# A recurrence's last steps by token halves, and value's low part moved ahead of the bonus product

## The edit

The seventh step's (d = 6) receptance products, on GpSimd, are made in two halves of 128 tokens, and TensorE's sums of them too, each in front of the last step's sums of the same half. The states of the last step are written to PSUM bank 2 and no longer to SBUF. On VectorE the low part of value's second half comes ahead of `ruk(0)`, which moves behind step 3; on TensorE `sum_ruk(0)` moves behind `project_gate(0)`.

```diff
     def times(t, n):
-        return t.unsqueeze(1).broadcast_to([P, n, T])
+        return t.unsqueeze(1).broadcast_to([P, n, t.shape[-1]])
...
+        def half_products_with_r(d, half):
+            tokens = HALVES[half]
+            pool.wait_ge(S["state_ready"], d + 1)
+            nc.gpsimd.tensor_tensor(rs[:, rows_of(d), tokens], times(r[:, CT - 1, tokens], width(d)),
+                                    s[:, d % RING, :, tokens], ALU.mult).then_inc(S["rs_by_pool"], 1)
...
-        for d in range(3, NS - 1):
+        for d in range(3, NS - 2):
             products_with_r(d)
+        for half in range(2):
+            half_products_with_r(NS - 2, half)
...
             if d == NS - 1:
+                states = banks[2][:, 0:T]
                 for half, tokens in enumerate(HALVES):
...
         v_low(0)
-        BETWEEN = {1: [lambda: gate_difference(0), lambda: gate_difference(1)], 2: [lambda: ruk(0), lambda: v_low(1)],
-                   4: [lambda: own_part(0), lambda: ruk(1)], 5: [lambda: own_part(1)]}
+        BETWEEN = {1: [lambda: gate_difference(0), lambda: gate_difference(1)], 2: [lambda: v_low(1)],
+                   3: [lambda: ruk(0)], 4: [lambda: own_part(0), lambda: ruk(1)], 5: [lambda: own_part(1)]}
...
         def end_last(half):
...
+            u = STEPS[NS - 2][1]
+            pe.wait_ge(S["rs_by_pool"], NS - 1 + half)
+            for n in range(2):
+                nc.tensor.matmul(y[1][u * MD:(u + 1) * MD, tokens], gather[:, 2 * u + n, :], rs[:, HS + 2 * u + n, tokens],
+                                 start=False, stop=n == 1, tile_position=(0, u * MD), skip_group_check=True)
             pe.wait_ge(S["rs_by_dve"], half + 1)
...
-                   3: [lambda: sum_ruk(0), lambda: project_gate(0)],
+                   3: [lambda: project_gate(0), lambda: sum_ruk(0)],
...
-        sum_last([3])
         end_last(0)
         variance(1)
         values(1)
```

## The computation

```python
def step(s, inp):
    k_l, v_l, w_l, r_l = inp
    a = k_l[..., :, None] * v_l[..., None, :]
    out = jnp.einsum('bhs,bhst->bht', r_l, faaaa * a + s)
    s_new = a + w_l[..., None] * s
    return (s_new, out)
...
_, outs = jax.lax.scan(step, s0, seq)
y = outs.transpose(1, 0, 2, 3)
gm = jnp.mean(y, axis=-1, keepdims=True)
gv = jnp.mean((y - gm) ** 2, axis=-1, keepdims=True)
y = ((y - gm) * jax.lax.rsqrt(gv + EPS)).reshape(B, L, C) * gn_w + gn_b
x = x + y * g @ Wo.T
```

## The kernel as it stood

| what | us |
|---|---|
| median of 3 runs (lowest, highest) | 113.15 (111.67, 113.96) |
| the profiled execution's own time | 112.65 |
| its span, slowest core (core 3) | 110.9 |
| spans of the 8 cores | 109.0 to 110.9 |
| busy TensorE, VectorE, ScalarE, GpSimd | 98.9, 83.9, 71.7, 54.5 |
| the eight-step recurrence on core 3 | about 78 to 96 |

### Its profile

How to read it: one execution, slowest core, us unless ns; L and a number is a source line. 1 busy time by engine, 2 the same in 40 slices (tenths; PEclk the granted TensorE clock), 3 DMA queues, 4 the chain that set the end, 5 groups by cost and what they waited for, 6 DMA issues and landing times.

```text
span 110.9 us, 2647 instructions; the slowest of 8 cores (109.0 to 110.9 us)
## 1 busy us (share of the span) xinstructions
PE 98.9 (89%) x933; PEld 70.3 (63%) x933; DVE 83.9 (76%) x213; ACT 71.7 (65%) x225; POOL 54.5 (49%) x105
## 2 busy tenths in 40 slices
PE   5993999999999999989998699899997999888990
PEld 2451987768585776738775465787786746544970
DVE  2364495979789697997959846876799999668852
ACT  4032169897959799598999833726636739644830
POOL 0003045993755709559488920065497995430000
PEclk9999589999999999999999999999999999999998
DMA  3995679993000000000000000000000000000002
GB/s 59 192 187 155 118 219 281 307 312 126 0 0 6 0 3 0 6 0 0 0 0 9 0 6 0 0 0 0 3 0 0 0 6 0 0 0 0 0 0 95
DMA packets 2028, 5.79 MB, mean 52 GB/s; under 512 B 480, under 2 KB 1504, under 8 KB 1888
## 3 DMA queue, kind: packets, MB, share of 16 engines
q1 hardware_dynamic: 1872, 5.37, 18.2%
q10 hardware_dynamic: 144, 0.26, 0.8%
HBM read 5.37 MB, written 0.26 MB: 51 GB/s over the span
## 4 chain that ended last, share of the span: by engine, by line
PE 42%; DVE 19%; ACT 14%; issue 9%; POOL 7%; DMA 5%; SPq 2%; DVEq 0%; ACTq 0%; POOLq 0%
PE bank L843 7%; PE bank L893 7%; ACT probs L686 6%; DMA params_sb<-params_dram 5%; POOL probs L436 4%; PE bank L874 4%; DVE neg_max L523 3%; DVE s L1262 3%; PE bank L813 3%; PE bank L1740 2%; DVE a L1241 2%; PE bank L1747 2%; PE bank L1524 1%; DVE X L568 1%; POOL X L447 1%
## 5 line engine op out<-in xcount | busy, mean ns | idle before, releaser
L436 POOL TENSOR_SCALAR probs<-probs,recip 128x256 f32<-128x256 f32 x63 | 29.3, 484 | 18.4 <-DVE recip L529 18.2
L686 ACT ACTIVATE probs<-bank,neg_max 128x256 f32<-128x256 f32 x64 | 29.7, 486 | 3.6 <-DVE neg_max L523 3.4
L843 PE MATMUL bank<-cd,qq 64*128 64x256 f32 x128 | 26.8, 406 | 2.3 <-ACT qq L694 1.9
L523 DVE TENSOR_REDUCE neg_max<-bank 128x2 f32<-128x512 f32 x32 | 21.1, 680 | 2.2 <-PE bank L843 1.7
L843 PEld LDWEIGHTS bank<-cd,qq 64*128 64x128 f32 x128 | 19.0, 200 | 3.6 <-ACT qq L694 2.3
L893 PE MATMUL bank<-pT,z 128*64 128x256 f32 x128 | 16.3, 388 | 1.8 <-DVE pT L561 1.2
L686 ACT ACTIVATION_READ_ACCUMULATOR probs<-bank,neg_max 128x1 f32 x64 | 13.9, 217 | 0.0
L893 PEld LDWEIGHTS bank<-pT,z 128*64 128x64 f32 x128 | 8.1, 136 | 8.8 <-ACT pT L712 4.2
L874 PEld LDWEIGHTS bank<-ident,probs 64*128 64x128 f32 x256 | 10.4, 138 | 4.5 <-ACT probs L686 2.5
L874 PE MATMUL bank<-ident,probs 64*128 64x64 f32 x256 | 11.9, 228 | 0.5 <-POOL probs L436 0.5
L561 DVE COPY pT<-bank 128x512 f32<-128x512 f32 x16 | 10.9, 683 | 0.5 <-PE bank L874 0.5
(11 more groups left out here) (178 smaller groups left out, 175.4 us busy)
## 6 DMA issues: line engine op xcount, KB each, us to landing
params_sb<-params_dram SPq DMA_DIRECT2D x1, 3600.0 KB, 15.1
cd<-ctx_dram SPq DMA_DIRECT2D x2, 192.0 KB, 6.9
params_sb<-params_dram SPq DMA_DIRECT2D x1, 322.5 KB, 6.9
params_sb<-params_dram ACTq DMA_DIRECT2D x1, 257.0 KB, 3.8
X<-x_dram SPq DMA_DIRECT2D x2, 128.0 KB, 3.4
params_sb<-params_dram SPq DMA_DIRECT2D x1, 256.0 KB, 6.0
out_dram<-X SPq DMA_DIRECT2D x2, 128.0 KB, 1.8
cd<-ctx_dram SPq DMA_DIRECT2D x2, 64.0 KB, 5.1
```

Of the source, the lines that this page charges most:

```text
L436: nc.gpsimd.tensor_scalar(row, row, recip[:, s, n:n + 1], 1.0, ALU.mult, ALU.mult)\
L523: nc.vector.tensor_reduce(neg_max[:, s, 2 * h:2 * h + 2], shape3(scores(g, h)), mybir.AxisListType.X, ALU.max, negate=True).then_inc(max_r ...
L686: nc.scalar.activation(probs[:, s, h, q, :], scores(g, h)[:, q * C:(q + 1) * C], ACT.Exp, bias=neg_max[:, s, n:n + 1], accum_out=sums[:, s ...
L843: ins = nc.tensor.matmul(scores(g, h)[:, q * C:(q + 1) * C], qq[HALF[h], m, v, q * P:(q + 1) * P], cd[HALF[h], m, :], start=True, stop=True)
```

## A guess before measuring

One chain through VectorE, GpSimd's running-sum products and TensorE was to set the end, ScalarE just behind. Gains of 0.3 and 0.05 us less 0.2 lost took 0.15 us off 113.15: 113.0 us, range 112.1 to 114.8.

## On the chip

Change in run time: +1.3%.

The changed kernel took 113.63 us (median of 21 runs, 112.83 to 121.91) where the kernel before took 112.25 us in 21 runs next to it (111.40 to 113.96). The ratio is 1.0129, 95% interval 1.0099 to 1.0159: the kernel became slower by 1.3%, or some 1.4 us. (Runs over 1.5% above the fastest of the same kernel are left out of the ratio; of the changed kernel these are 121.91, 114.80 and 114.56 us.) The profiled execution took 114.24 us, and its slowest core, core 7, had a span of 112.5 us.

The account below looks back on a forecast made before the run.

Parts of the forecast that it names:

- VectorE waits for GpSimd when both read only SBUF: At the first bonus product (1.14 us from 83.00): it ends 0.28 us after GpSimd's gate sum, so VectorE seems to wait.
- the bonus product goes ahead of GpSimd's key product near 85.3: At the moved bonus product, both want to start there; if VectorE is first, it loses no wait there.
- The likeliest case: Whole change: 0.3 and 0.05 us gained, 0.2 us lost, so 0.15 us less than 113.15, or 113.0 us.
- The 0.65 us: On VectorE, value's second copy and the spread copy come some 0.65 us sooner.
- the other outcome: GpSimd's key product first at 85.3: bonus product waits 1.2 us, all 1.4 us later, with the passes 1.6, or 114.8 us.
- The 0.3 us to be gained if VectorE goes first: Near 85.3: about 0.3 us of the saving is left after the next such wait, if VectorE is first.
- Value's low part ahead of the product: On VectorE ahead of the bonus product: value's low part can start at 83.1 instead of 84.06.
- The tail: At the end: halves and states in PSUM gain perhaps 0.05 us; four passes moved behind first-half values lose 0.2.
- The moved passes: Seventh step's four second-half passes, moved behind values of the first half: 0.2 to 0.25 us, on the path.

## Looking back

### Why the prediction was wrong

The main cause of the measured outcome: the bonus products (receptance, `faaaa` and key, all in SBUF) now stand on VectorE where GpSimd has just begun a product of its own. They take 1.49 and 1.39 us, where the kernel before had 1.14 and 0.47 us, and everything behind comes 1.39 us later. With the reordering alone the kernel took 113.23 us, 1.0163 times the kernel before (1.0097 to 1.0229); with all of the change but the reordering it took 111.66 us, 1.0018 times (0.9988 to 1.0049). With the change whole, and GpSimd's key product held until the first bonus product is done, it took 111.76 us, 1.0021 times (0.9983 to 1.0059).

- **That VectorE waits for GpSimd when both read only SBUF** was right. The trace of before had it: the product of 1.14 us ended 0.28 us behind GpSimd's sum. With receptance taken from PSUM the first bonus product took 0.46 us inside GpSimd's key product, with the order of the changed kernel kept. The Trainium skill, page "SBUF — State Buffer", section "Who interferes with whom", states the rule: an instruction of VectorE with two SBUF inputs contends with one of GpSimd that reads SBUF, one with at most one such input, outside VectorE's 2-port modes, does not, and whoever issues first decides who is blocked. The traces agree: 1.49 us with two inputs in SBUF and 0.46 us with one.
- **That the bonus product goes ahead of GpSimd's key product near 85.3** is the step that failed. The likeliest case saw that both engines want to start there, with value's copies some 0.65 us sooner than before, and let VectorE be first. GpSimd was first, by 0.04 us (85.54 against 85.58) in the profiled core and by 0.04 to 0.06 us on all eight, and by as much with the reordering alone. The durations of the two bonus products, 1.48 or 1.49 and 1.39 or 1.40 us, are the same on all eight cores too, so this is no coin toss. The 0.65 us was the term that hid it. Taken from GpSimd's old start of 86.03 it gives 85.38 (an estimate); VectorE's old scan start of 85.10, less the 0.96 us by which value's low part comes forward, plus the 1.12 us from a scan's start to the next instruction (83.00 less 81.88), gives 85.26, so VectorE would be first by 0.1 us. But GpSimd's product came 0.78 us sooner, counted from the third scan's start, and 0.13 us more than forecast is enough to turn the order.
- **The size of the other outcome**, which the prediction named as the strongest way to the other side, was nearly right: the bonus product was to wait 1.2 us and all to come 1.4 us later, or 1.6 us with the passes that move behind the first half. It stood for some 1.03 us (1.49 less 0.46), and the delay at the end of the second bonus product was 1.39 us. That the second product would fall behind a running product as well was right too: as the next scan is late, GpSimd has run dry, and starts right when the scan ends, 0.15 us ahead of the bonus product.
- **The 0.3 us to be gained if VectorE goes first** was the right size. With GpSimd held back for the bonus product, the stretch from the first scan to the end took 0.40 us less than before, of which the rest of the change had 0.10 us (32.23, 32.63 and, without the reordering, 32.53 us).
- **Value's low part ahead of the product** brought what follows it forward by a little more than the 0.65 us of the prediction: counted from the third scan's start, the spread copy came 0.81 us sooner (2.68 us for 3.49) and GpSimd's key product 0.78 us sooner (3.37 us for 4.15). None of it was left, since VectorE stood still behind that key product.
- **The tail** (the seventh step's products and sums by halves, with four of TensorE's passes moved to the second half, and the last states in PSUM) was sized wrong on the gaining side. The prediction said 0.05 us gained and 0.2 us lost, the gain so small because ScalarE's exponential ends at 94.61 and the square starts at 94.66. But ScalarE starts an instruction before the one ahead has ended: in the changed kernel the square starts 0.32 us behind the start of an exponential of 0.42 us, in the kernel before 0.47 us behind. By the chain of before, the square waited for TensorE's sums of the first half (up to 94.64); in the chain of the changed kernel it stands behind ScalarE's exponential alone, and it comes 0.15 us sooner; no run separates the halves from the states in PSUM. The moved passes cost 0.16 us, estimated at 0.2 to 0.25, and 0.10 us came back behind the third square (1.51 us from there to the first residual sum, for 1.61), for which no run shows the reason. So where 0.15 us were to be lost net, the run without the reordering has 0.10 us gained in the stretch from the first scan to the end.

The direction was wrong: 0.15 us less was forecast, some 1.4 us more was measured. The expected time of 113.0 us rested on a median of 113.15 us from three runs, and the median of 21 runs of the same kernel was 112.25 us; that 113.63 us lies no further than 0.6 us from the expected time is luck. It lies in the range of 112.1 to 114.8 us since the range reached up to the other outcome; the measured ratio on 113.15 us would give 114.6 us, in the range too.

### What to carry to other kernels

Look in the timeline for VectorE instructions with two SBUF inputs that take longer than their like, and see if they end a fixed time after one of GpSimd (here 0.27 or 0.28 us for 256 columns, 0.14 for 128): that is a wait that no list of waits shows. An instruction can be moved out of such a wait into a worse one, so find GpSimd's next start at the new place too; if the two lie within 0.1 us of each other, settle the order with a semaphore (here it won back 1.68 us in the stretch from the first scan to the end) or put one input into PSUM (1.00 us, with a copy that cost some 0.17 us itself and the second bonus product left as it was). A forecast that can't tell which engine goes first has two likely times, and should not put the better one down as the likeliest.

### What the runs showed of the hardware

- GpSimd is slowed too: its receptance product that started 0.32 us before the end of VectorE's first bonus product took 1.46 us in the changed kernel (86.75 against 87.07), where its other products of that size took 1.26 to 1.31 us. With receptance of the bonus product in PSUM, two such products together took 2.55 us.
- When VectorE asks while a row of GpSimd's products stands ready, it gets its turn at the next boundary: before, the second bonus product started at 88.39 and was done at 88.86, in the middle of three products of GpSimd that took 4.10 us (87.25 to 91.35). It did not wait for the row to end. With GpSimd's key product held back, it started at 86.68, some 0.5 us ahead of the boundary (an estimate: 85.90 plus 1.27), and took 0.77 us.
- A scan of 512 columns with its decay factors in PSUM and its products in SBUF took 1.21 to 1.23 us on every core of all six kernels, with GpSimd at work beside it or not.
